# Transformer layer on eight cores: SyncE left out of three stage barriers

### What does this kernel compute?

```python
# per core: x is [2048 tokens, 2048 channels], 16 query heads, 4 key/value heads, head size 128, f32
x = x + attention(layernorm(x))
x = x + ffn(layernorm(x))

def attention(x):
    q, k, v = x @ wq.T + bq, x @ wk.T + bk, x @ wv.T + bv
    q = q * cos_q + rotate_half(q) * sin_q        # tables indexed by head
    k = k * cos_k + rotate_half(k) * sin_k
    scores = einsum('btkgd,bskd->bkgts', q, k) / sqrt(128) + tril(ones)
    out = einsum('bkgts,bskd->btkgd', softmax(scores), v)
    return out @ wo.T + bo

def ffn(x):                                        # hidden size 8192
    return gelu(x @ proj1.T + b1) @ proj2.T + b2
```

### Which lines change?

Three of the calls of `full_barrier` get `skip_sync=True`: before stage B0, before stage B1 and before stage D. The waits of the other four engines there, and the loads' own waits, stay as they are.

```diff
@@ -291,7 +291,7 @@
             vTb = esB2.enter_context(
                 nc.sbuf_tensor("vTb", [128, NT * KVD], BF16))
-            full_barrier()
+            full_barrier(skip_sync=True)
             with ExitStack() as esB:
```

### Where does the old version spend its time?

How to read it: one execution, slowest core, us unless ns; L and a number is a source line. 1 busy time by engine, 2 the same in 40 slices (tenths; PEclk the granted TensorE clock), 3 DMA queues, 4 the chain that set the end, 5 groups by cost and what they waited for, 6 DMA issues and landing times.

```text
span 3636.2 us, 52324 instructions; the slowest of 8 cores (3629.8 to 3636.2 us)
## 1 busy us (share of the span) xinstructions
PE 3173.1 (87%) x20240; PEld 1621.2 (45%) x20240; DVE 1427.7 (39%) x2429; ACT 998.8 (27%) x1828; POOL 33.8 (1%) x64
## 2 busy tenths in 40 slices
PE   4199988888888887996799999999929999999999
PEld 1034436565565655442344444444404444444444
DVE  2502237777777776223323132221332222312223
ACT  3124456666666664113100101001021001010010
POOL 0000000000000000000000000000000000000000
PEclk8599999999999999998899999999969999999999
DMA  5122200000000000662455656565835555555566
GB/s 188 46 58 77 75 24 2 2 2 2 2 2 2 2 2 24 194 201 70 119 149 153 157 146 153 150 152 146 221 121 142 149 153 149 153 153 152 152 159 189
DMA packets 620067, 381.12 MB, mean 105 GB/s; under 512 B 7089, under 2 KB 605489, under 8 KB 615730
## 3 DMA queue, kind: packets, MB, share of 16 engines
q1 hardware_dynamic: 611762, 344.23, 36.2%
q0 software_dynamic: 8064, 33.56, 2.5%
HBM read 352.60 MB, written 25.17 MB: 104 GB/s over the span
## 4 chain that ended last, share of the span: by engine, by line
PE 74%; ACT 10%; DVE 7%; issue 5%; DMA 3%; DVEq 0%; ACTq 0%; SPq 0%; POOLq 0%
PE psh L933 24%; PE pso L953 24%; PE psqk L384 8%; ACT xn L539 8%; PE pso L643 6%; PE pvps L502 6%; DVE xn L559 3%; PE ps_t L488 2%; PE psvt L333 2%; DMA xstg<-xT 1%; PE sc L478 1%; DMA xn<-r1T 1%; ACT qbuf L518 1%; DVE t L810 1%; DVE qbuf L813 1%
## 5 line engine op out<-in xcount | busy, mean ns | idle before, releaser
L933 PE MATMUL psh<-qbuf,p1bf 128*128 128x512 bf16 x4096 | 890.0, 380 | 76.4 <-DVE p1bf L876 76.4
L953 PE MATMUL pso<-qbuf,p2bf 128*128 128x512 bf16 x4096 | 885.3, 379 | 11.8 <-ACT qbuf L969 11.8
L933 PEld LDWEIGHTS psh<-qbuf,p1bf 128*128 128x128 bf16 x4096 | 401.8, 98 | 563.7 <-issue 83.5
L539 ACT ACTIVATE xn<-sc 128x896 bf16<-128x896 f32 (+7 forms) x736 | 554.1, 774 | 308.2 <-PE sc L478 259.5
L953 PEld LDWEIGHTS pso<-qbuf,p2bf 128*128 128x128 bf16 x4096 | 400.2, 98 | 496.9 <-issue 15.5
L969 ACT ACTIVATE qbuf<-psh,b1f 128x1024 bf16<-128x1024 f32 x128 | 142.7, 1115 | 1400.1 <-PE psh L933 1400.1
L876 DVE CAST p1bf<-p1stg 128x2048 bf16<-128x2048 f32 x128 | 156.9, 1227 | 692.3 <-PE psh L933 635.2
L910 DVE CAST p2bf<-p2stg 128x2048 bf16<-128x2048 f32 x128 | 157.1, 1227 | 620.7 <-PE pso L953 529.8
L478 PE MATMUL sc<-kbuf,qbuf 128*128 128x512 bf16 x1024 | 293.7, 381 | 91.2 <-ACT xn L539 75.7
L559 DVE COPY xn<-ps_t 128x2048 bf16<-128x2048 bf16 x256 | 312.0, 1219 | 96.2 <-PE ps_t L488 96.2
L488 PE MATMUL ps_t<-ident_s,xn 128*128 128x128 bf16 x4096 | 270.8, 219 | 80.7 <-DVE xn L559 76.9
(11 more groups left out here) (86 smaller groups left out, 1187.2 us busy)
## 6 DMA issues: line engine op xcount, KB each, us to landing
p1stg<-p1T SPq DMA_DIRECT2D x128, 1024.0 KB, 7.7
p2stg<-p2T SPq DMA_DIRECT2D x128, 1024.0 KB, 7.2
wstg<-wqT SPq DMA_DIRECT2D x16, 1024.0 KB, 6.0
wstg<-woT SPq DMA_DIRECT2D x16, 1024.0 KB, 10.4
xblk<-xT SPq DMA_DIRECT2D x16, 1024.0 KB, 6.5
xstg<-xT SPq DMA_DIRECT2D x8, 1024.0 KB, 6.1
xstg<-xT POOLq DMA_DIRECT2D x8, 1024.0 KB, 6.2
r1T<-r1b POOLq DMA_DIRECT2D x16, 512.0 KB, 7.4
```

Source lines behind the costliest of these rows:

```text
L539: last = s.activation(p_sb[u % 3]()[:, il:ih], sc[sh][:, il - h0:ih - h0], AF.Exp, bias=f32(bias), scale=f32(D ** -0.5), accum_out=acc)
L933: ins = t.matmul(psh[hc % 2][:, sl], p1bf[hc % 2][:, c * 128:(c + 1) * 128], xn2[:, c * TH + ns * SWT: c * TH + (ns + 1) * SWT], start=(c ...
L953: ins = t.matmul(pso2[i % 2][:, sl], p2bf[i % 2][:, hc * 128:(hc + 1) * 128], hblk[:, hc * TH + ns * SWT: hc * TH + (ns + 1) * SWT], start ...
```

### What were the times without the change?

| | before |
|---|---|
| time, median of 3 runs | 3639.96 us (3638.79 to 3641.22) |
| profiled execution, its own time | 3637.75 us |
| span of its slowest core | 3636.2 us |
| PE busy | 3173.1 us (87%) |
| DVE busy | 1427.7 us (39%) |
| ACT busy | 998.8 us (27%) |
| chain that ended last | PE 74%, ACT 10%, DVE 7%, issue 5%, DMA 3% |

### Did it help?

The edit saved 0.62% of the run time.

With SyncE out of the three barriers the ratio of the times is 0.9938, 95% interval 0.9924 to 0.9951: the five runs that are compared took 3614.89 to 3619.13 us (median 3617.71), 22.6 us less than before by the ratio (17.8 to 27.7 by its interval). In some executions of any of these kernels the cores of one die or of both get a lower granted clock and take longer; the comparisons leave those out, and the trace of the kernel with late loads, disturbed so on cores 0 to 3, is read on cores 4 to 7.

What follows compares the result with a forecast made beforehand. In three places weight loads issued after SyncE's barrier bound the kernel while compute engines stood still. Savings of 7.0, 6 and 7.2 us sum to 20.2, with 1.5 for the clock 21.7: 3618 us, range 3613 to 3625.

Steps and rivals of the forecast that it cites:

- The early loads start during the stage before, find idle queues and land in time: At all three barriers: the first two loads of each group start early on idle DMA queues, landing before the barrier opens.
- The strongest fear: Early transfers disturb the normalisation passes or attention they overlap, losing over 20 us: 3648 us; held unlikely, slower given 0.02.
- First place: Barrier before stage B0 (wvT): the first load, 8.46 us, leaves the path; 6.0 to 7.8 us saved, 7.0 taken.
- Second place: Barrier before stage B1 (wkT): the 5.87 us load and its issue go, cast and handover stay; 6 us saved.
- Third place: Barrier before stage D (woT): the load's 7.03 us and part of the 0.26 us before it go; 7.2 us saved.
- 1.5 us more from TensorE restarting at the low clock less often: Restarts before B1 and D lose about 2 us each; with gaps of 2 us part may vanish, counted as 1.5 us.
- The parts add, since TensorE bounds what follows: Behind all three barriers: no slack swallows the savings, as TensorE starts earlier and bounds what follows; sum 20.2 us.

Runs made afterwards that it cites:

- late loads: The changed kernel with the first load of each group held until the last event of the stage before; ratio to the kernel before the change 1.0029.

### Why was the prediction right?

The main cause of the measured 22.6 us (ratio 0.9938) is that the first weight loads of three stages no longer begin after the barrier: by that the gaps in front of the stages are 6.2, 5.9 and 6.6 us shorter in the median of the cores, stage B1, at the start of which TensorE's clock now mostly stays up, another 2.0 us, and stage D 0.3; that is 21.0 us in the traces, inside the interval of 17.8 to 27.7. Before, every compute engine stood idle behind each of the three barriers while a load of 1 MB came in. With the same three barriers free of SyncE but the loads made to wait for the last event of the stage before, the gain was gone: the ratio to before was 1.0029 (0.9991 to 1.0067), and the three gaps were back at 19.5, 8.1 and 9.4 us. So it is the start of the loads, and not SyncE's pass through the barrier, that costs. Of the mechanism behind it the Trainium skill says that DMA engines do not wait on semaphores, the wait is the issuing sequencer's (DMA: Bandwidth & Descriptors, Anatomy of one DMA — SWDGE (gpsimd) path, a section on loads that GpSimd issues). The trace agrees for SyncE's queue: on the slowest core before, the wkT load began at 229.64 us, 0.17 us after the V eviction that the barrier waited for; on that of the kernel after, the first wkT load was issued at 153.55 us.

*The early loads start during the stage before, find idle queues and land in time.* Right in the last point, on which the gain rests: the cast in front of stages B1 and D follows the last event of the stage before with no load in between. The first two points were only partly so. The woT loads start two stages ahead, not during the attention: issued at 471.16 and 484.98 us on the slowest core, they had landed by 491 us, while the K and Q projection ran to 502.7 us. The first wvT load is issued before the last load of x has landed, and the first wkT load, at 153.55 us, before the last wvT load has, at 155.65 us. The strongest fear, that the early transfers would hold back the normalisation or the attention, did not come true: the attention took 918.90 us against 918.82, and the normalisation passes behind the last load of x took 58.2 us in both kernels. The K and Q projection, which the woT loads do overlap, took 287.29 us with the third barrier alone changed, against 287.54 before. The last load of x took 6.5 us in the median of the cores against 6.3.

*First place, 7.0 us, because the later pair of wvT loads still waits for buffers that casts after the barrier free.* Right in kind: the gap went from 18.55 to 12.38 us, 6.2 us less, inside the 6.0 to 7.8 us of the forecast, and to 11.50 with this barrier alone. Of the 14.2 us that were left on the slowest core, the last load took 10.03, more than the 6.61 to 8.46 us that the forecast allowed; on that core the part was worth 4.4 us. The last two wvT loads start 1.1 us apart there, in the slowest core before 2.8 us apart; that this makes the last one longer was not tested.

*Second place, 6.0 us, the wkT load that leaves the path.* Measured 5.9: the gap fell from 7.74 to 1.79 us, and the same with this barrier alone.

*Third place, 7.2 us, the woT load.* Measured 6.6 on the median core (9.26 to 2.62) and 7.0 between the slowest cores of the two kernels. The forecast took the load's 7.03 us from the slowest core; the median of the first woT load over the eight cores before was 6.65 us.

*1.5 us more from TensorE restarting at the low clock less often.* The size was near, 2.3 us by the medians of the two stages, but it came from one place only. Stage B1 was 2.0 us shorter on seven of eight cores, where the granted clock stayed at 1.00 over the short gap. This is core 5 of the kernel after, with the gap in the second line and the first matmuls of B1 in the third (columns of the windows: stretch, length, busy us and count of PE, PEld, DVE, ACT, POOL, granted clock, DMA share, GB/s):

```profile
211.50:219.47 7.97, 7.28 (x33) 2.84 (x30) 0.00 (x0) 1.41 (x3) 0.00 (x0) 1.00 0.00 0
219.47:221.26 1.79, 0.00 (x1) 0.03 (x2) 1.48 (x2) 0.00 (x0) 0.00 (x0) 1.00 0.00 0
221.26:224.26 3.00, 3.00 (x14) 1.36 (x15) 0.88 (x1) 0.00 (x0) 0.00 (x0) 1.00 0.68 201
```

In stage D the low restart stayed on seven of eight cores although the gap is as short. These are the windows of the slowest core: the end of the attention, its last product, the gap, and the start of D at 0.50:

```profile
1400.00:1424.00 24.00, 16.54 (x214) 12.28 (x210) 17.14 (x40) 12.12 (x32) 0.00 (x0) 0.97 0.00 1
1424.09:1430.34 6.25, 6.24 (x64) 6.07 (x64) 0.00 (x0) 0.00 (x0) 0.00 (x0) 0.58 0.01 3
1430.34:1432.95 2.61, 0.00 (x1) 0.03 (x1) 1.48 (x2) 0.60 (x1) 0.00 (x0) 0.97 0.46 82
1432.95:1435.95 3.00, 3.00 (x8) 1.07 (x9) 0.88 (x1) 0.00 (x0) 0.00 (x0) 0.50 0.94 314
```

So the clock does not simply stay down from the last product on: it was at 0.58 there, back at 0.97 in the gap, and fell again. On core 6 of the same kernel it did not fall again. There it was back at full speed 2.3 us before the last product ended (0.73 over that product, first line), and stage D started at 1.00 and took 221.0 us, against 222.4 to 222.9 on the other seven:

```profile
1415.42:1420.43 5.01, 5.01 (x64) 4.84 (x64) 0.00 (x0) 0.00 (x0) 0.00 (x0) 0.73 0.01 3
1420.43:1423.27 2.84, 0.01 (x2) 0.13 (x2) 1.70 (x2) 0.60 (x1) 0.00 (x0) 1.00 0.60 167
1423.27:1426.27 3.00, 3.00 (x14) 1.36 (x14) 0.67 (x1) 0.00 (x0) 0.00 (x0) 1.00 1.00 336
```

With the third barrier alone changed it was the same on one core, where the clock was back 2.1 us before the end of the last product; on the other fourteen cores of the two kernels it came back 0.6 to 1.3 us before that end and fell again. This goes together on all 16 cores, but that the one causes the other was not tested, and why the clock mostly holds over the gap before B1 stays open.

*The parts add, since TensorE bounds what follows.* Right to about a microsecond: with one barrier changed at a time only its own gap moved, by 7.1, 6.0 and 6.6 us against 6.2, 5.9 and 6.6 together, and the times were 6.9, 10.6 (interval 0 to 20.7) and 8.4 us shorter.

### What carries over to other kernels?

A barrier that includes the engine which issues the loads turns the first load of every stage into exposed time; if the loads have waits of their own for the buffers they overwrite, that engine can be left out. The price is read from the chain of waits: a load that starts right at a barrier's end, with all engines idle, is worth about its own duration (the woT load took 6.65 us in the median, its part of the gain was 6.6), and where more loads are needed than there are buffers, only the first ones come free. To check such a reason, leave the barrier out but put the old start time back: if the gain goes, it was the start time.

### What did the runs show of the hardware?

After an equal gap before stage B1, with TensorE idle for about 2.5 us, the granted clock at the start of the next stage was 1.00 on 13 of 16 cores (the kernel after and the one with the second barrier alone) and 0.50 on three; it cost those about 1.6 us each (287.1 against 285.5 us for stage B1). After a gap of 2.6 us before stage D, behind an attention whose last product ran partly at 0.50, it was 0.50 on 14 of 16 cores (the kernel after and the one with the third barrier alone). The last of the four 1 MB loads of wvT, which starts 1.1 us behind another one, took 7.0 to 10.0 us on the eight cores of the kernel after, while the first wkT load in front of stage B1, with a second one issued 0.5 us behind it, took 5.5 to 7.6 us on the eight cores before.
